# Another issue order for the pieces of a two-layer graph kernel, on all five engines and the DMA queue

## The diff under test

The same pieces with the same waits are issued in another order by all five engines and on SyncE's queue. The pieces themselves are unchanged. The only number of instructions that changes is that of the warming products: at the start 12 for 9 (beside 20 at the very beginning), at the end 42 for 43. The explicit extra waits handed to the pieces stay the same. Lists cut to three stretches of TensorE and to some of SyncE and ScalarE:

```diff
# SyncE
-            load_adj(7, 1); load_adj(7, 2); load_adj(7, 3); transpose_of(2, 0); transpose_of(2, 1); store(0)
-            store(1); transpose_of(2, 2); transpose_of(2, 3); load_x(8); load_adj(8, 0); load_adj(8, 1)
-            load_adj(8, 2); load_adj(8, 3); transpose_of(3, 0); transpose_of(3, 1); store(2); load_x(9)
+            load_adj(7, 1); load_adj(7, 2); load_adj(7, 3); store(0); load_adj(8, 0); transpose_of(2, 0)
+            transpose_of(2, 1); load_x(8); transpose_of(2, 2); transpose_of(2, 3); load_adj(8, 1)
+            load_adj(8, 2); load_adj(8, 3); load_adj(9, 0); store(1); load_adj(9, 1); load_adj(9, 2)
+            transpose_of(3, 0); transpose_of(3, 1); store(2); load_x(9); transpose_of(3, 2); transpose_of(3, 3)
...
# ScalarE
-            y1_hi_of(0); e1T_of(1); unmask_of(3, 0); inv_deg_bc_of(2); h_hi_of(2); unmask_of(3, 1); e2_of(0)
-            hT_of(2); y1_hi_of(1); e1T_of(2); h3_hi_of(0); inv_deg_bc_of(3); h3T_hi_of(0); g3T_hi_of(0)
+            y1_hi_of(0); e1T_of(1); unmask_of(3, 0); h_hi_of(2); h_hi_of(3); hT_of(2); inv_deg_bc_of(2)
+            e2_of(0); y1_hi_of(1); e1T_of(2); unmask_of(3, 1); h3_hi_of(0); inv_deg_bc_of(3); h3T_hi_of(0)
...
# TensorE, start
-            degrees_of(0); zT_of(0); inv_deg_bc_of(0, (s_degmax, 1)); keep_warm(3); agg1_of(0, (s_invbc, 1))
-            root1_of(0, (s_hT, 1)); keep_warm(3); degrees_of(1, (s_agg1T, 1)); rel1_of(0)
-            inv_deg_bc_of(1, (s_degmax, 2)); keep_warm(3); agg1_of(1, (s_invbc, 2)); zT_of(1, (s_y1T, 1))
-            y1_of(0); root1_of(1, (s_hT, 2)); rel1_of(1); degrees_of(2, (s_agg1T, 2)); agg2_of(0, (s_y1lo, 1))
+            zT_of(0); degrees_of(0); keep_warm(2); inv_deg_bc_of(0, (s_degmax, 1)); keep_warm(4)
+            agg1_of(0, (s_invbc, 1)); root1_of(0, (s_hT, 1)); degrees_of(1, (s_agg1T, 1)); rel1_of(0)
+            inv_deg_bc_of(1, (s_degmax, 2)); keep_warm(4); agg1_of(1, (s_invbc, 2)); zT_of(1, (s_y1T, 1))
+            y1_of(0); keep_warm(2); root1_of(1, (s_hT, 2)); degrees_of(2, (s_agg1T, 2)); rel1_of(1)
...
# TensorE, middle
-            rel1_of(8); agg2_of(7, (s_y1lo, 8)); h3T_of(6, (s_degmax, 10)); value_of(5, 0)
-            conv2_of(7, (s_agg2T, 8)); value_of(5, 1); inv_deg_bc_of(9, (s_h3Tlo, 7), (s_g3Tlo, 7))
-            score_of(6, 0); score_of(6, 1); score_of(6, 2); y1_of(8, (s_x2, 8)); zT_of(9, (s_y1T, 9))
+            degrees_of(9, (s_agg1T, 9)); rel1_of(8); h3T_of(6, (s_degmax, 10)); conv2_of(7, (s_agg2T, 8))
+            value_of(5, 0); value_of(5, 1); score_of(6, 0); score_of(6, 1); score_of(6, 2)
+            inv_deg_bc_of(9, (s_h3Tlo, 7), (s_g3Tlo, 7)); zT_of(9, (s_y1T, 9)); y1_of(8, (s_x2, 8))
...
# TensorE, end
-            h3T_of(14, (s_h3Tlo, 14), (s_g3Tlo, 14)); keep_warm(3, gnn_c); value_of(13, 0); value_of(13, 1)
+            h3T_of(14, (s_h3Tlo, 14), (s_g3Tlo, 14)); value_of(13, 0); value_of(13, 1); keep_warm(6, gnn_c)
             score_of(14, 0); score_of(14, 1); score_of(14, 2); score_of(14, 3); value_of(13, 2); value_of(13, 3)
             keep_warm(7, gnn_c); h3T_of(15, (s_h3Tlo, 15), (s_g3Tlo, 15)); keep_warm(10, gnn_c); score_of(15, 0)
-            score_of(15, 1); score_of(15, 2); value_of(14, 0); score_of(15, 3); value_of(14, 1); value_of(14, 2)
-            keep_warm(12, gnn_c); value_of(14, 3); value_of(15, 0); keep_warm(9, gnn_c); value_of(15, 1)
-            keep_warm(2, gnn_c); value_of(15, 2); value_of(15, 3)
+            score_of(15, 1); score_of(15, 2); score_of(15, 3); value_of(14, 0); value_of(14, 1); value_of(14, 2)
+            value_of(14, 3); keep_warm(7, gnn_c); value_of(15, 0); value_of(15, 1); keep_warm(12, gnn_c)
+            value_of(15, 2); value_of(15, 3)
```

More of the change, by code:

```diff
@@ L270, in _ @@
-            load_adj(8, 2); load_adj(8, 3); transpose_of(3, 0); transpose_of(3, 1); store(2); load_x(9)
[L271 to L289, removed]
+            transpose_of(1, 1); load_x(7); transpose_of(1, 2); load_adj(7, 0); transpose_of(1, 3)
@@ new lines, in _ @@
+            load_x(10); load_adj(10, 0); load_adj(10, 1); load_adj(10, 2); load_adj(10, 3); store(3)
+            transpose_of(5, 0); transpose_of(5, 1); load_x(11); transpose_of(5, 2); transpose_of(5, 3); store(4)
+            load_adj(11, 0); load_adj(11, 1); load_adj(11, 2); load_adj(11, 3); transpose_of(6, 0)
+            transpose_of(6, 1); load_adj(12, 0); load_x(12); load_adj(12, 1); load_adj(12, 2); load_adj(12, 3)
+            transpose_of(6, 2); transpose_of(6, 3); transpose_of(7, 0); transpose_of(7, 1); store(5); load_x(13)
@@ new lines, in _ @@
+            transpose_of(7, 2); transpose_of(7, 3); load_adj(13, 0); load_adj(13, 1); store(6); load_adj(13, 2)
+            load_adj(13, 3); transpose_of(8, 0); transpose_of(8, 1); transpose_of(8, 2); transpose_of(8, 3)
+            load_x(14); store(7); load_adj(14, 0); load_adj(14, 1); load_adj(14, 2); transpose_of(9, 0)
+            transpose_of(9, 1); load_adj(14, 3); transpose_of(9, 2); transpose_of(9, 3); load_x(15)
+            load_adj(15, 0); load_adj(15, 1); load_adj(15, 2); load_adj(15, 3); transpose_of(10, 0)
@@ new lines, in _ @@
+            transpose_of(10, 1); transpose_of(10, 2); store(8); store(9); transpose_of(10, 3)
+            transpose_of(11, 0); transpose_of(11, 1); transpose_of(11, 2); transpose_of(11, 3)
+            transpose_of(12, 0); transpose_of(12, 1); store(10); store(11); transpose_of(12, 2)
+            transpose_of(12, 3); transpose_of(13, 0); transpose_of(13, 1); transpose_of(13, 2)
+            transpose_of(13, 3); transpose_of(14, 0); transpose_of(14, 1); store(12); transpose_of(14, 2)
+            transpose_of(14, 3); transpose_of(15, 0); transpose_of(15, 1); store(13); store(14)
@@ L291, in _ @@
+            transpose_of(15, 2); transpose_of(15, 3); store(15)
             for i in range(2):
@@ L368, in _ @@
[L368 to L377, removed]
@@ new lines, in _ @@
+            rstd2_of(4); z2_of(4); rstd1_of(8); prob_lo_of(3, 0); prob_lo_of(3, 1); z1_of(8); prob_lo_of(3, 2)
+            prob_lo_of(3, 3); rstd2_of(5); z2_of(5); prob_lo_of(4, 0); prob_lo_of(4, 1); rstd1_of(9)
+            prob_lo_of(4, 2); prob_lo_of(4, 3); z1_of(9); rstd2_of(6); z2_of(6); prob_lo_of(5, 0)
+            prob_lo_of(5, 1); rstd1_of(10); prob_lo_of(5, 2); prob_lo_of(5, 3); rstd2_of(7); z1_of(10); z2_of(7)
+            prob_lo_of(6, 0); rstd1_of(11); prob_lo_of(6, 1); z1_of(11); prob_lo_of(6, 2); prob_lo_of(6, 3)
@@ new lines, in _ @@
+            rstd2_of(8); z2_of(8); prob_lo_of(7, 0); prob_lo_of(7, 1); rstd1_of(12); prob_lo_of(7, 2); z1_of(12)
+            prob_lo_of(7, 3); rstd2_of(9); z2_of(9); prob_lo_of(8, 0); prob_lo_of(8, 1); rstd1_of(13)
+            prob_lo_of(8, 2); prob_lo_of(8, 3); z1_of(13); rstd2_of(10); z2_of(10); prob_lo_of(9, 0)
+            prob_lo_of(9, 1); rstd1_of(14); z1_of(14); prob_lo_of(9, 2); prob_lo_of(9, 3); rstd2_of(11)
+            z2_of(11); prob_lo_of(10, 0); prob_lo_of(10, 1); prob_lo_of(10, 2); prob_lo_of(10, 3); rstd2_of(12)
@@ new lines, in _ @@
+            exp_of(0, 2); e2_of(2); unmask_of(4, 1); t4_of(1, 0); t4_of(1, 1); exp_of(0, 3); h_hi_of(4)
+            hT_of(4); y1_hi_of(3); inv_deg_bc_of(4); unmask_of(5, 0); h_hi_of(5); exp_of(1, 0); t4_of(1, 2)
+            t4_of(1, 3); h3_hi_of(2); exp_of(1, 1); g3T_hi_of(2); h3T_hi_of(2); e1T_of(4); exp_of(1, 2)
+            e2_of(3); exp_of(1, 3); unmask_of(5, 1); t4_of(2, 0); t4_of(2, 1); y1_hi_of(4); inv_deg_bc_of(5)
+            unmask_of(6, 0); t4_of(2, 2); hT_of(5); unmask_of(6, 1); h3_hi_of(3); exp_of(2, 0); exp_of(2, 1)
@@ new lines, in _ @@
+            g3T_hi_of(3); h3T_hi_of(3); h_hi_of(6); t4_of(2, 3); e1T_of(5); e2_of(4); t4_of(3, 0); exp_of(2, 2)
+            exp_of(2, 3); hT_of(6); t4_of(3, 1); inv_deg_bc_of(6); y1_hi_of(5); unmask_of(7, 0); unmask_of(7, 1)
+            t4_of(3, 2); t4_of(3, 3); exp_of(3, 0); h3_hi_of(4); h_hi_of(7); exp_of(3, 1); h3T_hi_of(4)
+            g3T_hi_of(4); e1T_of(6); e2_of(5); exp_of(3, 2); exp_of(3, 3); t4_of(4, 0); t4_of(4, 1)
+            inv_deg_bc_of(7); y1_hi_of(6); t4_of(4, 2); h_hi_of(8); exp_of(4, 0); t4_of(4, 3); exp_of(4, 1)
@@ new lines, in _ @@
+            h3_hi_of(5); hT_of(7); unmask_of(8, 0); g3T_hi_of(5); h3T_hi_of(5); e1T_of(7); exp_of(4, 2)
+            e2_of(6); t4_of(5, 0); exp_of(4, 3); t4_of(5, 1); t4_of(5, 2); unmask_of(8, 1); inv_deg_bc_of(8)
+            t4_of(5, 3); y1_hi_of(7); hT_of(8); exp_of(5, 0); exp_of(5, 1); h_hi_of(9); unmask_of(9, 0)
+            h3_hi_of(6); g3T_hi_of(6); h3T_hi_of(6); e1T_of(8); e2_of(7); exp_of(5, 2); exp_of(5, 3)
+            t4_of(6, 0); t4_of(6, 1); inv_deg_bc_of(9); y1_hi_of(8); t4_of(6, 2); unmask_of(9, 1); hT_of(9)
@@ new lines, in _ @@
+            y1_hi_of(10); hT_of(11); exp_of(8, 0); t4_of(8, 2); t4_of(8, 3); unmask_of(12, 0); h3_hi_of(9)
+            exp_of(8, 1); h_hi_of(12); g3T_hi_of(9); h3T_hi_of(9); e1T_of(11); e2_of(10); exp_of(8, 2)
+            exp_of(8, 3); inv_deg_bc_of(12); t4_of(9, 0); t4_of(9, 1); t4_of(9, 2); y1_hi_of(11)
```

(88 more changed lines are left out.)

251 lines of the change are left out of this document (73 added, 178 removed).

## What the kernel has to compute

```python
h = relu(layernorm(x))
# first layer, twice: root product plus a mean over the neighbours, then elu
def conv(x, w_rel, w_root, b):
    out = einsum('bnd,de->bne', x, w_root) + b
    for r in range(2):
        agg = einsum('bij,bid->bjd', masks[r], x) / deg[r]     # masks[1] = (adj == 1)
        out = out + einsum('bjd,de->bje', agg, w_rel[r])
    return out
x = x + elu(conv(elu(conv(h, w_rel1, w_root1, b1)), w_rel2, w_root2, b2))
# second layer: attention over the neighbours
h = relu(layernorm(x))
scores = where(adj == 1, leaky_relu(einsum('bid,bjd->bij', h * a_0, h), 0.2), -9e15)
x = x + einsum('bij,bjd->bid', softmax(scores), h)
```

## Baseline

| | before |
|---|---|
| median of three runs | 304.92 us (302.41 to 305.38) |
| profiled execution: time / span of its trace | 304.92 us / 303.1 us |
| TensorE busy | 285.3 us (94%), mean granted clock 0.993 |
| TensorE weight loads | 215.5 us (71%) |
| VectorE busy | 258.7 us (85%) |
| ScalarE busy | 230.9 us (76%) |
| GpSimd busy | 177.2 us (58%) |
| chain that ended last | PE 30%, DMA 12%, issue 5%, DVE 4%, ACT 4% |
| transposes, issue to landing | 3.2 us (median of 64) |

### Profiler output for the unedited kernel

The page is one execution under the profiler, slowest core; times in us unless marked ns, Lnnn a source line. Parts: engine busy times, 40 slices in busy tenths (PEclk is TensorE's granted clock), DMA queues, the critical chain, the costliest instruction groups (busy, mean ns, idle before and its releaser), DMA issues.

```text
span 303.1 us, 7662 instructions
## 1 busy us (share of the span) xinstructions
PE 285.3 (94%) x2338; PEld 215.5 (71%) x2338; DVE 258.7 (85%) x858; ACT 230.9 (76%) x403; POOL 177.2 (58%) x275
## 2 busy tenths in 40 slices
PE   7798989999999998998999899999999999999993
PEld 7456666868677766767677687777877867777792
DVE  4867998798999996995989999989988888988673
ACT  1756467989889687987798688878998697888850
POOL 2367157876957955583878757675867654642000
PEclk9799999999999999999999999999999999999999
DMA  7875403285857678596639857349476475156664
GB/s 212 274 245 173 138 5 70 40 213 105 238 140 166 146 175 142 120 210 97 197 75 206 184 101 210 64 98 223 107 171 144 109 119 88 37 138 119 92 136 113
DMA packets 95038, 42.73 MB, mean 141 GB/s; under 512 B 69906, under 2 KB 86804, under 8 KB 94996
## 3 DMA queue, kind: packets, MB, share of 16 engines
q1 hardware_dynamic: 93696, 41.96, 60.7%
q10 hardware_dynamic: 1300, 0.27, 0.5%
HBM read 21.24 MB, written 4.19 MB: 84 GB/s over the span
## 4 chain that ended last, share of the span: by engine, by line
PE 30%; DMA 12%; issue 5%; DVE 4%; ACT 4%; POOL 1%; SPq 1%; DVEq 0%; ACTq 0%; POOLq 0%
DMA probT<-prob_parts 12%; PE gnn_b L966 5%; PE gnn_a L966 3%; PE value_ps L1085 2%; PE score_ps L1076 2%; PE score_ps L1070 2%; PE score_ps L1072 2%; ACT prob_parts L507 2%; PE score_ps L1065 2%; PE value_ps L1090 2%; PE value_ps L1087 2%; PE gnn_b L1044 1%; PE gnn_b L1042 1%; PE gnn_c L1016 1%; PE gnn_c L1005 1%
## 5 line engine op out<-in xcount | busy, mean ns | idle before, releaser
L361 POOL TENSOR_TENSOR prob_parts<-prob,prob_parts 128x512 f16<-128x512 f32 x56 | 66.1, 1181 | 56.1 <-ACT prob_parts L507 55.5
L507 ACT ACTIVATE prob_parts<-score,exp_bias 128x512 f16<-128x512 f32 x64 | 45.9, 717 | 4.5 <-DMA probT<-prob_parts 4.4
L501 ACT ACTIVATE prob<-score,exp_bias 128x512 f32<-128x512 f32 x64 | 46.2, 721 | 3.5 <-DVE exp_bias L798 3.2
L788 DVE CUSTOM_DVE_ANT_0 score<-score_ps,t 128x512 f32<-128x512 f32 x64 | 42.5, 679 | 1.3 <-ACT t L493 1.2
L493 ACT ACTIVATE t<-score_ps 128x512 f32<-128x512 f32 x64 | 37.0, 596 | 7.6 <-DVE row_min L788 4.2
L1085 PE MATMUL value_ps<-h_hi,probT 128*128 128x130 f16 x256 | 36.1, 221 | 6.0 <-DMA probT<-prob_parts 5.3
L1070 PE MATMUL score_ps<-h3T_hi,g3T_hi 128*128 128x512 f32 x64 | 37.0, 578 | 0.0
L1087 PE MATMUL value_ps<-h_lo,probT 128*128 128x130 f16 x256 | 35.9, 219 | 0.0
L1085 PEld LDWEIGHTS value_ps<-h_hi,probT 128*128 128x128 f16 x256 | 24.2, 97 | 14.6 <-DMA probT<-prob_parts 8.7
L437 ACT ACTIVATE unmask<-adj_in 128x1024 bf16<-128x1024 int32 x32 | 33.7, 1054 | 0.0
L329 POOL TENSOR_SCALAR z<-x_in,neg_mean,rstd 128x128 f32<-128x128 f32 x60 | 32.9, 561 | 0.8 <-POOL rstd L319 0.8
(11 more groups left out here) (108 smaller groups left out, 742.1 us busy)
## 6 DMA issues: line engine op xcount, KB each, us to landing
adj_in<-in_adj SPq DMA_DIRECT2D x64, 256.0 KB, 3.7
x_in<-in_x SPq DMA_DIRECT2D x16, 256.0 KB, 3.0
out<-y_out SPq DMA_DIRECT2D x16, 256.0 KB, 2.7
probT<-prob_parts SPq DMA_TRANSPOSE x64, 3.2
w_root_sb<-in_L_gnn_w_root ACTq DMA_DIRECT2D x2, 64.0 KB, 3.3
w_rel_sb<-in_L_gnn_w_rel ACTq DMA_DIRECT2D x2, 64.0 KB, 4.1
a_cols<-in_L_gnn_a ACTq DMA_DIRECT2D x4, 0.5 KB, 6.4
b_rows<-in_L_gnn_b ACTq DMA_DIRECT2D x2, 0.5 KB
```

The lines of the kernel that those rows point to most:

```text
L361: nc.gpsimd.tensor_tensor(prob_parts[t % 2][:, NODES:2 * NODES], prob[t % 2][:], prob_parts[t % 2][:, 0:NODES], ALU.subtract).then_inc(s_p ...
L501: nc.scalar.activation(prob[t % 2][:], score[n % 3][:], ACT.Exp, scale=-1.0, bias=exp_bias[b % 2][:, t:t + 1]).then_inc(s_prob, 1)
L507: nc.scalar.activation(prob_parts[t % 2][:, 0:NODES], score[n % 3][:], ACT.Exp, scale=-1.0, bias=exp_bias[b % 2][:, t:t + 1]).then_inc(s_p ...
L788: nc.vector.tensor_tensor_reduce(out=score[n % 3][:], in0=score_ps[n % 3][:], in1=t4[t % 2][:], scale=-SLOPE, scalar=3e38, op0=ALU.add, op ...
```

## On the chip

Change in run time: +0.72%.

| | before | after |
|---|---|---|
| median, 20 executions each | 304.33 us | 306.06 us |
| ratio, 95% interval | | 1.0072 (1.0044 to 1.0101) |
| profiled execution: time / span | 304.92 / 303.1 us | 304.58 / 302.8 us |
| TensorE busy | 285.3 us (94%) | 285.0 us (94%) |

The change makes the kernel 0.7% slower by the ratio.

The account below looks back on a forecast made before the run. The prediction took TensorE to bound the kernel, with only 17.8 us of idling for an order to act on. Its terms summed as 304.9 - 0.5 - 0.3 - 1.5 = 302.6 us, range 298 to 307 us.

Parts of the forecast that it names:

- the end: Last 43.1 us: a chain with two probability tiles' buffers, order hardly changed, so TensorE's 6.95 us of idling stay.
- The bound: Whole kernel: TensorE bounds it, and an order can only act on its 17.8 us of idling.
- The start: First 60 us: z transposes inside the first mask wait gain 0.5 us, a shorter broadcast-degrees wait 0.3 us.
- The middle: 60 to 260 us: scores ahead of values give transposes longer to land; about 1.5 of 4.4 us back.
- The rival that was named: In-order queue: transposes 0.4 us later in 12 of 16 batches, about 307 us; slower by over 1%: 0.20.

Follow-up runs that it names:

- the kernel with the bad seam: Changed order up to 255 us, the old order for what is left, on all engines; 309.93 us, ratio 1.0155 to the kernel before.

## Review

### Why the prediction was wrong

**The main cause.** The prediction said 302.6 us, a gain of 2.3 us; the kernel took 306.06 us for 304.33, a loss of 0.7%. A loss of this size comes from the last 35 us: with the changed order put into those alone, and the old order everywhere else, the kernel took 305.74 us, ratio 1.0072 (1.0041 to 1.0104), beside the change's 1.0072. There a 16 KB block of TensorE's instructions is read while the transposes of the last batch's first two tiles are in flight. They landed in 5.11 and 4.65 us for 3.22 and 3.14, TensorE idled 2.14 us for the first of them, ran at half its clock for 3.4 us after that, and the last stretch, from the first score conversion of the last batch to the end, took 21.3 us for 19.3. With the changed order kept and only that read moved (48 instructions fewer ahead of it, TensorE occupied about as long) the two landed in 3.24 and 3.12 us and the stretch took 19.4 us. That kernel took 304.72 us, ratio 1.0043 (1.0010 to 1.0075); so the late transposes are shown to make the last stretch 2 us longer, and their share of the whole 0.7% is not settled, as the intervals overlap. The traces show one execution each. The clocks suggest that the loss comes and goes with the half clock: of the change's 18 executions behind the ratio, the 13 with a mean granted clock under 0.996 have a median of 306.07 us, the other five one of 304.48.

**The step that failed: the end.** The prediction said that its order hardly changes, so that its 6.95 us of TensorE's idling in the last 43 us stay. The chain of the end, exponentials, residue, transpose, value, with only two buffers for the probabilities, was named rightly, and hardly any piece of it moved. But a few moved values and warming products also moved the point at which TensorE's instruction stream asks for its next block, from 293.3 to 289.1 us in the traces, that is from a gap between the data of two pairs of transposes into the middle of one. TensorE idled 7.6 us there for 6.95, and the half clock came on top. The order made it dearer: the twelve warming products stand between values of the last batch instead of ahead of them, took 3.75 us for 2.89 at the half clock, and let the next value product begin at 297.02 us, 0.9 us after its transpose had landed.

**The bound: right, with one gap.** TensorE is busy 285.0 us of 302.8, and its work is unchanged but for two warming products more. The prediction took the 18 us of idling for all that an order can act on. Here it acted on the clock too: the warming products behind the late transpose are the same instructions and took longer.

**The start, 0.8 us forecast (0.5 us by transposes of z inside the wait for the first mask, 0.3 us by a shorter wait for the broadcast degrees): some of it in the trace, none in the time.** The transposes of z did run inside that wait (2.18 us of waiting became 0.65 and 0.69, though in four other traces of the old start it is 1.1 to 1.9), and the row that began at 40.17 us began at 38.42. Most of that lead is the half clock that only the profiled execution of before shows there: in the same four traces the row stands at 38.73 to 39.02 us, so that the order is worth 0.3 to 0.6 us. The wait for the broadcast degrees grew from 1.13 to 1.31 us, and the reading behind it was wrong: ScalarE's list has the same eight unmasks ahead of that broadcast in both kernels, and in the new one `h_hi_of(3)` besides. The first value product then waited 1.75 us. With the start alone put back into the old order the kernel took 306.3 us, ratio 1.0071 (1.0034 to 1.0108): no worth of the start is seen in the time.

**The middle, 1.5 us forecast (scores ahead of values, so that transposes have longer to land): not there.** TensorE idled 3.0 us for 4.4 between 60 and 260 us in the first two traces, which looks like the forecast. But three other kernels with the changed middle idled 4.1, 4.4 and 4.4 us there, and two others with the old middle 4.1 and 3.4. So the term was read from waits that differ from one execution to the next. The changed middle between the old start and the old end took 304.24 us, ratio 1.0029 (1.0001 to 1.0058): no gain.

**The rival that was named: the right object, another mechanism.** It had transposes come late because loads and stores with unmet waits stand ahead of them in their queue, some 0.4 us in each of 12 batches, and put the time at about 307 us where the gains fail too. Its sum doesn't hold: twelve times 0.4 us is 4.8 us, which gives 307.4 us with the gains and 309.7 without. Transposes did come late, but by a read on another queue, and what decided was one pair at the end. That the measured 306.06 us lies inside the range of 298 to 307 us, whose upper end is that figure, is luck.

**What stays open.** Kernels without the late pair still stand at 1.0043 (changed order, read moved) and 1.0029 (changed middle), the end alone at 1.0072; the shares add up to more than the whole, within intervals of 0.3% each way. Whether the middle costs some 0.3% wasn't settled. Nor was it shown that a read moved into the flight of the last batch makes the old order slower: the attempt put the read ahead of the flight, at 285.2 us, and the kernel took 302.89 us (0.9978, 0.9948 to 1.0008).

### What to carry to other kernels

Where an end is a chain of short transfers, look at the DMA view for what else is in flight: a block of instructions is a transfer too, and its place moves with the number of instructions ahead of it, so that warming products there are a handle on it, fewer and longer ones moving the read back. The handle is coarse: 36 instructions more moved it from 293.3 to 285.2 us, where 290 to 291.5 had been aimed at. A gain in idling that two traces show is worth an experiment and no more when executions spread wider than it: here more traces of the same stretch took it away. Parts of two orders can't be mixed at any point: one value product put ahead of its transpose by a seam cost a wait of 5.15 us and a kernel of 309.9 us.

### What the runs showed of the hardware

- A read of one 16 KB block on an instruction queue held up transposes in flight: for 1.3 to 1.5 us hardly a packet started, and one or both of a pair took 4.6 to 5.1 us from issue to landing, in three kernels (the change, the change with the old start, the old kernel with the changed end). With the read ahead of or behind their data both took 3.1 to 3.2 us in the five others.
- It isn't only the end. In all eight traces together, 91 transposes have such a read under way at some time between 1.25 and 2.95 us after their issue, which is about when their data move, and their median is 4.1 us; that of the other 421 is 3.2 us. Late ones are among these as well (58 over 4 us), so a read isn't the only thing that delays a transpose.
- What a late transpose costs hangs on who waits for it. In the old kernel's own trace two reads met another pair (4.72 and 4.25 us): TensorE came to the first of them 4.8 us after it had landed, and ScalarE waited 0.72 us for its buffer.
- The Trainium skill, page "Runtime: NRT & Kernel Launch", section "Instruction fetch mechanics", says that an engine's instructions are refilled in 16 KiB blocks by the sequencer's own DMA queue, and calls the cost of crossing such a block "mostly hidden". The trace agrees on the blocks: 20 on q8, 0.33 MB in all. For the engine that executes them the cost is hidden here as well, as far as the trace of the change shows it: each of TensorE's waits in its list of waits is for another engine or for a transpose. For the transposes beside them it is not, and the measurement decides.
- Waits of TensorE of 2.14, 2.08 and 1.80 us for these transposes each went with 3.4 us at half the granted clock, which began between 0.15 us before and 0.5 us after the wait's end; 24 warming records that began in it took 3.75, 4.35 and 3.85 us for 2.89. In the kernels with a late transpose the mean granted clock of the executions was 0.992 to 0.994, in those without it 0.995 to 0.997 (the kernel with the bad seam, which waited 5.15 us, had 0.987).
